# A decoder layer stack on eight cores: attention blocks with the output weights scaled on GpSimd, and layers with a new order of values, norms and maxima

## The chip, the cores and the metric

The kernel runs on the 8 cores of one Trainium2 chip; each core computes one of the 8 sequences of the batch by itself, and no core talks to another. The time is that of the slowest core, in device microseconds. Medians over several executions are compared; the profile is one further execution, read on its slowest core (core 7).

## What is computed

Each core holds a sequence of 128 tokens with 128 features. It passes three stages, each added to its input.

Stage 1 is eight attention blocks with a linear attention, where `fmap(t) = elu(t) + 1`:

```
Q = fmap(x @ Wq + bq);  K = fmap(x @ Wk + bk);  value = x @ Wv + bv
KV = sum_s K * value;   Ksum = sum_s K            # one number per feature
Z = 1 / (Q * Ksum + 1e-6);  V = Q * KV * Z
x = ln(gelu(V @ Wo + bo) + x);  h = gelu(x @ W1 + b1)
x = ln(gelu(h @ W2 + b2) + x)
```

Stage 2 is one gated cross attention with a context. Stage 3 is six layers of local attention (16 heads of 64 features, a window of 32 tokens back) with a gated feed-forward part:

```
q, k, v = split(shift(x) @ Wqkv);  q = rot(l2norm(q) * qs);  k = rot(l2norm(k) * ks)
p = softmax(8 * q k^T + window mask);  x = (p v) @ Wo + x
x = a * gelu(gate) @ W2 + b2 + x      # a, gate from shift(x), layer norm, W1
```

## The kernel before, in words

Everything is written out by hand: each of the five engines has its own list of instructions, in the order in which the program issues them, and waits for semaphores that other engines raise. There is no planner; an engine that waits holds up everything behind the wait on that engine. SyncE issues all transfers; weights of the layers stream in behind the blocks.

**A block** (`attn_block`, one on each engine). Tokens lie along the free dimension, features on partitions. TensorE multiplies the keys and queries into two PSUM banks (line 316, with biases and a 1 added beforehand, so that the bank holds x + 1), the values (317), a residual (319), and then `fold(n, 0, FILL_V)` (321): in blocks 0 to 3 a number of filler multiplications, in blocks 4 to 7 sixteen multiplications that combine weights for the layers, and two fillers. ScalarE makes the two exponentials (599) and loads the table for the gelu (600). VectorE makes `eluf`, the feature maps `kf` and `qf`, the sum `ksum` beside `kf`, the denominator `den` (782), the sum `kvsum` (784), the reciprocal `rden` (787) and the product `vv` (789). TensorE then multiplies `vv` by Wo (325), ScalarE applies the gelu (602), and a layer norm follows, whose reciprocal root is a power on GpSimd (1016). The feed-forward half of the block is not touched.

**A layer** (`layer` on each engine). The 16 heads go in four quads (0 to 3). For each quad TensorE projects queries and keys into a bank (425; the first quad in two halves, 410 and 414), ScalarE squares them (649), VectorE sums the squares (895) and makes the two products of the rotation (901, 910), GpSimd guards the sums (1046), adds the products (1051) and scales the keys (1057) by an inverse norm that ScalarE makes as a logarithm (656) and an exponential (660). TensorE transposes them (445), ScalarE or VectorE copies them out (671, 933), TensorE writes the window masks (459) and adds the scores (468), VectorE takes row maxima `mx` (923) and from them the offsets `off` (926), ScalarE makes the exponentials with their sums (679). Then the weights are normalised (947 on VectorE, 1063 on GpSimd), transposed (483), copied, and multiplied with the values (502).

The values (435) already contain the output projection: four heads with 128 columns each fill a bank. `V_BANKS` names the banks: quad 0 and quad 2 share bank 6, quad 1 has bank 7, quad 3 bank 1. `S_BANKS` gives the scores of the even quads banks 4 and 5, of the odd quads banks 6 and 7, so that quad 1's masks wait until the values of quads 0 to 2 have been copied (`masks`, 453 to 455).

Of the kernel before, what the change touches and what calls it, by code (L numbers as in the profile page):

```python
# [23 lines left out]
S, D = 128, 128  # L24
# [6 lines left out]
EPS_DEN, EPS_LN1 = 1e-6, 1e-6  # L31
W_K, W_Q, W_V, W_O, W_F1, W_F2, W1_COLS = 0, 128, 256, 384, 512, 1024, 1536
# [3 lines left out]
FILL_V0, FILL_V, FILL_LN = 5, 8, 7  # L36
# [23 lines left out]
V_BANKS = [6, 7, 6, 1]  # L60
S_BANKS = [(4, 5), (6, 7)]
# [72 lines left out]
def program(nc, A):  # L134
    ctx = ExitStack()
    with ctx:
# [19 lines left out]
        ones_row = sb("ones_row", [1, 128])  # L156
        ones_h = sb("ones_h", [1, 128], BF16)
# [17 lines left out]
        ekq, eluf, kqf = (sb(n, [128, 2, S]) for n in ("ekq", "eluf", "kqf"))  # L175
        kf, qf = kqf[:, 0, :], kqf[:, 1, :]
        den, rden, vv, junk, act1, yy = (sb(n, [128, S]) for n in ("den", "rden", "vv", "junk", "act1", "yy"))
# [26 lines left out]
        mx3 = [sb(f"mx3_{i}", [128, 2, 2]) for i in range(QUADS)]  # L204
# [59 lines left out]
        def _(pe):  # L264
# [46 lines left out]
            def attn_block(n):  # L311
# [10 lines left out]
                if n == 0:  # L322
                    pe.wait_ge(sem("w1_in0"), 16)
                pe.wait_ge(sem("vv_ready"), n + 1)
                pe.matmul(ps[3][:, 0:D], vv[:, :], w[:, W_O:W_O + D], start=False, stop=True).then_inc(sem("o_ps"), 1)
# [102 lines left out]
            def values(l, t):  # L428


                if t == 2:
                    pe.wait_ge(*at("v_sb", 0, l))
                if t == 3:
                    pe.wait_ge(*at("ab_ready", 2, l))
                pe.matmul(ps[V_BANKS[t]][:, :], xs[:, :], wvo[:, l, 4 * t:4 * t + 4, :].rearrange("p h f -> p (h f)"),  # L435
                          start=True, stop=True).then_inc(by("v_ps", t), 1)
# [12 lines left out]
            def masks(l, t):  # L449
# [3 lines left out]
                if t == 1:  # L453
                    pe.wait_ge(*at("v_sb", 1, l))
                    pe.wait_ge(*at("v_sb", 2, l))
# [50 lines left out]
            def layer(l):  # L506
# [13 lines left out]
                scores(l, 0)  # L520
                values(l, 2)
                turn_qk(l, 1)
                masks(l, 1)
                scores(l, 1)
                turn_qk(l, 2)
                values(l, 3)
                masks(l, 2)
                scores(l, 2)
                turn_qk(l, 3)
# [55 lines left out]
        def _(act):  # L585
# [28 lines left out]
            act.wait_ge(sem("scratch_made"), 2)  # L614
# [86 lines left out]
            def layer(l):  # L701
# [49 lines left out]
        def _(dve):  # L751
# [17 lines left out]
            def attn_block(n):  # L769
                p = par1[:, n, :]  # L770

                for k in range(2):
                    dve.wait_ge(sem("ekq_sb"), 2 * n + k + 1)
                    e = st.mark(dve.tensor_scalar(eluf[:, k, :], ekq[:, k, :], 1.0, -1.0, ALU.min, ALU.add))
                st.settle(e - 1)
                st.mark(dve.scalar_tensor_tensor(out=kf, in0=eluf[:, 0, :], scalar=1.0, in1=ps[0][:, 0:S], op0=ALU.add,
                                                 op1=ALU.max, accum_out=ksum[:, 0:1]))
                st.settle(e)
                q = st.mark(dve.scalar_tensor_tensor(out=qf, in0=eluf[:, 1, :], scalar=1.0, in1=ps[1][:, 0:S], op0=ALU.add,
                                                     op1=ALU.max))  # L780
                st.settle(q)
                d = st.mark(dve.tensor_scalar(den[:, :], qf, ksum[:, 0:1], EPS_DEN, ALU.mult, ALU.add))
# [377 lines left out]
```

## Time and profile before

| | us |
|---|---|
| median of 3 runs | 302.82 (302.72 to 302.97) |
| profiled execution | 303.21 |
| its span on the slowest core | 301.4 |
| TensorE busy | 261.2 |
| VectorE busy | 180.6 |
| ScalarE busy | 174.5 |
| GpSimd busy | 77.5 |

The span is the time from the first to the last instruction on a core. Busy times of different engines overlap, and TensorE's contains the fillers, so they don't say what sets the end; for that the page follows, from the last instruction back, what released each one. The eight blocks lie between about 8 and 111 us of the span, the six layers between about 129 and 301.

### The profile page before, as it was taken

What the parts mean: (1) busy time and instruction counts of PE and PEld (TensorE: products, weight loads), DVE (VectorE), ACT (ScalarE), POOL (GpSimd) and SP (SyncE); (2) the same over time, 40 slices, a digit from 0 to 9 for tenths busy, and PEclk for the clock granted to TensorE, in tenths of its full rate; (3) what the DMA queues carried; (4) which work ended last, traced back from release to release, by engine and by line L of the source; (5) the groups of instructions that cost most, each with busy time, mean ns of one, the idle gap of its engine ahead of it and who ended that gap; (6) DMA issues with size and microseconds to landing.
All of it is one profiled execution on the core that took longest, in us unless ns stands there. A gap on an engine that the chain in (4) does not pass through costs nothing.

```text
span 301.4 us, 4704 instructions; the slowest of 8 cores (300.2 to 301.4 us)
## 1 busy us (share of the span) xinstructions
PE 261.2 (87%) x1640; PEld 168.3 (56%) x1640; DVE 180.6 (60%) x520; ACT 174.5 (58%) x495; POOL 77.5 (26%) x131
## 2 busy tenths in 40 slices
PE   1988988879888789887999799989989997999796
PEld 0554554557556564444854575466546653854484
DVE  2435435353453533579648954994699379748953
ACT  1333523357466652057856875786678567956772
POOL 1020101201012100256105501740263046105510
PEclk9999999999999999799999999999999999999999
DMA  6999991003334000000005001400220050000000
GB/s 120 268 337 274 281 355 60 1 9 133 139 139 141 0 3 0 0 0 3 1 0 215 0 0 29 185 0 3 94 117 3 0 188 25 1 2 0 0 1 11
DMA packets 4633, 23.65 MB, mean 78 GB/s; under 512 B 897, under 2 KB 1793, under 8 KB 3073
## 3 DMA queue, kind: packets, MB, share of 16 engines
q1 hardware_dynamic: 4610, 23.36, 23.6%
q8 instruction: 13, 0.21, 0.3%
q14 instruction: 10, 0.08, 0.1%
HBM read 23.29 MB, written 0.07 MB: 77 GB/s over the span
## 4 chain that ended last, share of the span: by engine, by line
PE 51%; DVE 27%; ACT 9%; issue 7%; POOL 3%; DMA 2%; SPq 0%; POOLq 0%; DVEq 0%; ACTq 0%
PE ps L274 7%; PE ps L502 6%; PE ps L425 4%; PE ps L468 4%; PE ps L435 3%; DVE mx L923 3%; PE ps L333 3%; PE ps L483 3%; DVE off L926 3%; PE ps L338 3%; PE ps L268 2%; POOL ln_r L1016 2%; DVE wf L901 2%; ACT L740 2%; PE ps L282 2%
## 5 line engine op out<-in xcount | busy, mean ns | idle before, releaser
L274 PE MATMUL ps<-ident_h 128*128 128x512 bf16 x223 | 61.5, 398 | 0.2 <-ACT wvo L593 0.2
L1016 POOL TENSOR_TENSOR ln_r<-mv,minus_half 128x1 f32<-128x1 f32 x25 | 13.8, 553 | 141.4 <-DVE mv L759 141.4
L1051 POOL TENSOR_TENSOR wf<-wf 128x512 f32<-128x512 f32 (+1 forms) x30 | 31.6, 1054 | 5.2 <-DVE wf L910 2.6
L274 PEld LDWEIGHTS ps<-ident_h 128*128 128x128 bf16 x223 | 21.2, 103 | 19.6 <-issue 4.1
L502 PE MATMUL ps<-pt,w 128*128 128x128 f32 x192 | 25.0, 278 | 0.0
L435 PE MATMUL ps<-wvo,xs 128*128 128x512 f32 x48 | 24.2, 606 | 0.0
L502 PEld LDWEIGHTS ps<-pt,w 128*128 128x128 f32 x192 | 22.8, 192 | 0.7
L901 DVE TENSOR_TENSOR wf<-ps,tabs 128x512 f32<-128x512 f32 x36 | 23.0, 678 | 0.0
L794 DVE TENSOR_TENSOR yy<-act,ps 128x128 f32<-128x128 f32 x16 | 4.6, 288 | 28.8 <-ACT act L610 21.1
L425 PE MATMUL ps<-w,xs 128*128 128x512 f32 x36 | 19.0, 610 | 2.0 <-DVE wf L910 2.0
L468 PE MATMUL ps<-qkt 64*128 64x128 f32 x192 | 17.2, 297 | 3.6 <-DVE qkt L933 2.7
L607 ACT ACTIVATE hh<-ps,par 128x128 f32<-128x128 f32 x32 | 9.1, 369 | 18.9 <-PE ps L333 18.9
L923 DVE TENSOR_REDUCE mx<-ps 128x2 f32<-128x256 f32 x48 | 18.0, 416 | 3.4 <-PE ps L468 3.4
L468 PEld LDWEIGHTS ps<-qkt 64*128 64x128 f32 x192 | 12.6, 186 | 13.2 <-ACT qkt L671 8.8
L664 ACT ACTIVATE w<-ps 128x512 f32<-128x512 f32 x24 | 14.4, 601 | 8.0 <-PE ps L435 8.0
L445 PE MATMUL ps<-cst,wf 128*128 128x128 f32 x96 | 15.2, 281 | 4.2 <-POOL wf L1057 4.2
L268 PE MATMUL ps<-cst,xn 128*128 128x128 f32 x25 | 8.4, 334 | 11.6 <-DVE xn L761 6.9
L1057 POOL TENSOR_TENSOR wf<-wf,inv 128x256 f32<-128x256 f32 x24 | 14.7, 613 | 9.3 <-ACT inv L660 8.8
L268 PEld LDWEIGHTS ps<-cst,xn 128*128 128x128 f32 x25 | 3.5, 140 | 23.0 <-DVE xn L761 18.2
L445 PEld LDWEIGHTS ps<-cst,wf 128*128 128x128 f32 x96 | 10.3, 141 | 10.0 <-issue 5.1
L599 ACT ACTIVATE ekq<-ps,minus_one 128x128 f32<-128x128 f32 x16 | 5.1, 364 | 17.8 <-PE ps L316 17.8
L1046 POOL TENSOR_SCALAR ss<-ss 128x4 f32<-128x4 f32 (+1 forms) x24 | 5.6, 234 | 38.0 <-DVE ss L908 33.7
(189 smaller groups left out, 570.5 us busy)
## 6 DMA issues: line engine op xcount, KB each, us to landing
w<-in_w_dram SPq DMA_DIRECT2D x6, 1557.0 KB, 8.4
wf<-in_wf_dram SPq DMA_DIRECT2D x6, 1024.0 KB, 5.8
w<-in_w_dram SPq DMA_DIRECT2D x7, 768.0 KB, 15.3
w<-in_w_dram SPq DMA_DIRECT2D x1, 576.0 KB, 7.0
qks<-in_qk_scale_dram SPq DMA_DIRECT2D x1, 384.0 KB, 22.8
cst<-in_consts_dram SPq DMA_DIRECT2D x1, 320.0 KB, 7.4
w<-in_w_dram SPq DMA_DIRECT2D x1, 192.0 KB, 4.8
tok<-in_x_dram SPq DMA_DIRECT2D x1, 64.0 KB, 2.1
```

Source lines behind the costliest of these rows:

```text
L268: pe.transpose(ps[5][:, 0:S], xn[:, :], ident).then_inc(sem("xnt_ps"), 1)
L274: pe.matmul(ps[bank][:, :].rearrange("p (h t) -> p h t", h=4), ident_h[:, :], ident_h[:, :].unsqueeze(1).to_broadcast([128, 4, 128]), star ...
L425: pe.matmul(ps[(t + 1) % 2][:, :], xs[:, :], w3[l % SLOTS][:, W_QK + 512 * t:W_QK + 512 * t + 512], start=True, stop=True).then_inc(by("qk ...
L435: pe.matmul(ps[V_BANKS[t]][:, :], xs[:, :], wvo[:, l, 4 * t:4 * t + 4, :].rearrange("p h f -> p (h f)"), start=True, stop=True).then_inc(b ...
L445: m = pe.transpose(ps[2 + t % 2][:, 128 * i:128 * i + 128], a3[t][:, 2 * i:2 * i + 2, :].rearrange("p a e -> p (a e)"), ident)
L468: m = pe.matmul(ps[S_BANKS[t % 2][p]][:, S * j:S * j + S], qkt[t % 2][f, j, :], qkt[t % 2][f, 2 + j, :], start=False, stop=True, skip_grou ...
L502: m = pe.matmul(ps[0][:, 0:S], v3[:, 4 * t + h, :], pt3[t % 2][:, h, :], start=False, stop=(t == QUADS - 1 and h == 3))
L901: dve.tensor_tensor(dst[t][:, :, :].rearrange("p (c h) e -> p c h e", c=2), bank, tabs[:, l, i, :, :].unsqueeze(2).to_broadcast([128, 2, 4 ...
L923: st.mark(dve.tensor_reduce(mx3[t][:, p, :], scores, AX.X, ALU.max))
L1016: pool.tensor_tensor(ln_r[:, :], mv[:, 1:2], minus_half[:, :], ALU.pow).then_inc(sem("ln_rstd"), 1)
L1051: pool.tensor_tensor(a, a, b[:, :, ::-1, :], ALU.add).then_inc(by("added", of), 1)
L1057: pool.tensor_tensor(a3[t][:, K_HEADS, :], a3[t][:, K_HEADS, :], inv3[t][:, K_HEADS].unsqueeze(2).to_broadcast([128, 4, DH]), ALU.mult)\
```

## The change

*Blocks.* With eps = 1e-6, V = Q KV / (Q Ksum + eps) is rewritten as KV / Ksum times (1 + r), where r = 1 / (-(Ksum / eps) Q - 1). The factor KV / Ksum is one number per feature, so it goes into the rows of Wo: `wos`. TensorE multiplies ones by `wos` and adds `rden` (now r) times `wos`. GpSimd makes from `ksum` the negative factor `kneg`, a guarded copy `kpos`, its inverse `kinv` by a power, and, once `kvsum` is there, `wos`. ScalarE makes the denominator from `qf` and `kneg`, and loads the gelu's table after that. VectorE makes `kf` straight from the exponential in one instruction, and no longer makes `den` and `vv`. The fillers ahead of the output are two in block 0 (five before) and four in blocks 1 to 3 (eight before); one more stands between the two multiplications.

*Layers.* The values of quad 2 go into bank 1, that of quad 2's projection, as do those of quad 3. They are made after the second transposition, and copied by ScalarE after the first exponentials; quad 1's masks and transposition stand ahead of them. Quad 3's values are made after the third scores. The inverse norms of quad 1 stand ahead of the squares of quad 3, and quad 1's transposed keys are copied ahead of quad 2's inverse norms. The row maxima are written behind the scores in the scores' own PSUM bank, not to SBUF.

```diff
-FILL_V0, FILL_V, FILL_LN = 5, 8, 7
+FILL_V0, FILL_V, FILL_O, FILL_LN = 2, 4, 1, 7
-V_BANKS = [6, 7, 6, 1]
+V_BANKS = [6, 7, 1, 1]
...
@@ TensorE, attn_block @@
                 fold(n, 0, FILL_V if n else FILL_V0)
-                if n == 0:
-                    pe.wait_ge(sem("w1_in0"), 16)
-                pe.wait_ge(sem("vv_ready"), n + 1)
-                pe.matmul(ps[3][:, 0:D], vv[:, :], w[:, W_O:W_O + D], start=False, stop=True).then_inc(sem("o_ps"), 1)
+                pe.wait_ge(sem("wos_ready"), n + 1)
+                pe.matmul(ps[3][:, 0:D], ones_col[:, 0:1].to_broadcast([128, S]), wos[:, :], start=False, stop=False)
+                keep_clock(FILL_O, 5)
+                pe.wait_ge(sem("rden_ready"), n + 1)
+                pe.matmul(ps[3][:, 0:D], rden[:, :], wos[:, :], start=False, stop=True).then_inc(sem("o_ps"), 1)
...
@@ TensorE, values @@
                 if t == 2:
-                    pe.wait_ge(*at("v_sb", 0, l))
+                    pe.wait_ge(*at("ab_ready", 2, l))
                 if t == 3:
-                    pe.wait_ge(*at("ab_ready", 2, l))
+                    pe.wait_ge(*at("v_sb", 2, l))
...
@@ TensorE, masks @@
                 if t == 1:
+                    pe.wait_ge(*at("v_sb", 0, l))
                     pe.wait_ge(*at("v_sb", 1, l))
-                    pe.wait_ge(*at("v_sb", 2, l))
...
@@ TensorE, layer @@
                 scores(l, 0)
+                masks(l, 1)
+                turn_qk(l, 1)
                 values(l, 2)
-                turn_qk(l, 1)
-                masks(l, 1)
                 scores(l, 1)
                 turn_qk(l, 2)
-                values(l, 3)
                 masks(l, 2)
                 scores(l, 2)
+                values(l, 3)
                 turn_qk(l, 3)
...
@@ ScalarE, attn_block @@
+                act.wait_ge(sem("kneg_ready"), n + 1)
+                act.wait_ge(sem("q_ready"), n + 1)
+                act.activation(den[:, :], qf, ACT.Identity, bias=minus_one[:, 0:1], scale=kneg[:, 0:1]).then_inc(sem("den_sb"), 1)
                 act.preload_act_table_set(GELU_TANH_SET)
...
@@ ScalarE, layer @@
                 logs(l, 1, every, 1)
+                inverse_norms(l, 1, every, 1)
                 squares(l, 3)
-                inverse_norms(l, 1, every, 1)
                 logs(l, 2, every, 2)
-                fetch_v(l, 2)
+                fetch_qk(l, 1)
                 inverse_norms(l, 2, every, 2)
-                fetch_qk(l, 1)
                 exps(l, 0)
                 logs(l, 3, every, 3)
+                fetch_v(l, 2)
                 inverse_norms(l, 3, every, 3)
...
@@ VectorE, attn_block, new @@
+                dve.wait_ge(sem("ekq_sb"), 2 * n + 1)
+                dve.scalar_tensor_tensor(out=kf, in0=ekq[:, 0, :], scalar=1.0, in1=ps[0][:, 0:S], op0=ALU.min,
+                                         op1=ALU.max, accum_out=ksum[:, 0:1]).then_inc(sem("ksum_ready"), 1)
+                dve.wait_ge(sem("ekq_sb"), 2 * n + 2)
+                st.mark(dve.tensor_scalar(eluf[:, :], ekq[:, 1, :], 1.0, -1.0, ALU.min, ALU.add))
+                st.settle()
+                dve.scalar_tensor_tensor(out=qf, in0=eluf[:, :], scalar=1.0, in1=ps[1][:, 0:S], op0=ALU.add,
+                                         op1=ALU.max).then_inc(sem("q_ready"), 1)
+                dve.wait_ge(sem("v_ps"), n + 1)
+                dve.wait_ge(sem("ksum_ready"), n + 1)
+                dve.scalar_tensor_tensor(out=junk[:, :], in0=ps[2][:, 0:S], scalar=p[:, P_BV:P_BV + 1],
+                                         in1=kf, op0=ALU.add, op1=ALU.mult, accum_out=kvsum[:, 0:1])\
+                    .then_inc(sem("kvsum_ready"), 1)
+                dve.wait_ge(sem("den_sb"), n + 1)
+                dve.reciprocal(rden[:, :], den[:, :]).then_inc(sem("rden_ready"), 1)
...
@@ VectorE, maxima @@
+                mx = ps[S_BANKS[t % 2][0]][:, MX_COLS:MX_COLS + 4].rearrange("p (c j) -> p c j", c=2)
...
-                    st.mark(dve.tensor_reduce(mx3[t][:, p, :], scores, AX.X, ALU.max))
+                    st.mark(dve.tensor_reduce(mx[:, p, :], scores, AX.X, ALU.max))
...
-                dve.scalar_tensor_tensor(out=off3[t][:, :, :], in0=mx3[t][:, :, :], scalar=-1.0,
+                dve.scalar_tensor_tensor(out=off3[t][:, :, :], in0=mx, scalar=-1.0,
...
@@ GpSimd, new, called at the start of each block @@
+            def scale_wo(n):
+                pool.wait_ge(sem("ksum_ready"), n + 1)
+                pool.tensor_scalar(kneg[:, :], ksum[:, :], -1.0 / EPS_DEN, None, ALU.mult).then_inc(sem("kneg_ready"), 1)
+                pool.tensor_scalar(kpos[:, :], ksum[:, :], KSUM_MIN, None, ALU.max).then_inc(sem("kpos_ready"), 1)
+                pool.wait_ge(sem("kpos_ready"), n + 1)
+                pool.tensor_tensor(kinv[:, :], kpos[:, :], minus_one[:, :], ALU.pow).then_inc(sem("kinv_ready"), 1)
+                if n == 0:
+                    pool.wait_ge(sem("w1_in0"), 16)
+                pool.wait_ge(sem("kinv_ready"), n + 1)
+                pool.wait_ge(sem("kvsum_ready"), n + 1)
+                pool.tensor_scalar(wos[:, :], w1[:, n, W_O:W_O + D], kinv[:, 0:1], kvsum[:, 0:1], ALU.mult, ALU.mult)\
+                    .then_inc(sem("wos_ready"), 1)
```

## Rows read from the trace of the kernel before

**Rows 1.** The page's chain that ended last, shares of the span by engine.

```profile
PE 51%; DVE 27%; ACT 9%; issue 7%; POOL 3%; DMA 2%; SPq 0%; POOLq 0%; DVEq 0%; ACTq 0%
```

**Rows 2.** Chain of waits in block 5: start us, length us, what.

```profile
86.64 0.63 ACT ekq L599 x2
...
89.42 0.36 DVE vv L789
89.82 0.50 PE ps L325 x2
```

**Rows 3.** VectorE's timeline, block 5: start, length, line, operation, out<-in, count.

```profile
87.03 0.48 DVE L774 TENSOR_SCALAR eluf<-ekq 128x128 f32<-128x128 f32 x2 [1.04 <-ACT ekq L599]
87.44 0.28 DVE L776 SCALAR_TENSOR_TENSOR kqf<-eluf,ps 128x128 f32<-128x128 f32 x1
...
88.43 0.95 DVE L787 RECIPROCAL rden<-den 128x128 f32<-128x128 f32 x1
```

**Rows 4.** TensorE's timeline, block 5, fillers behind the fold.

```profile
88.59 0.61 PE L274 MATMUL ps<-ident_h 128*128 128x512 bf16 x2
```

**Rows 5.** Groups by line, whole span: shapes, count, busy us, mean ns, idle before.

```profile
L274 PE MATMUL ps<-ident_h 128*128 128x512 bf16 x223 | 61.5, 398 | 0.2 <-ACT wvo L593 0.2
...
L1016 POOL TENSOR_TENSOR ln_r<-mv,minus_half 128x1 f32<-128x1 f32 x25 | 13.8, 553 | 141.4 <-DVE mv L759 141.4
...
L607 ACT ACTIVATE hh<-ps,par 128x128 f32<-128x128 f32 x32 | 9.1, 369 | 18.9 <-PE ps L333 18.9
...
L1046 POOL TENSOR_SCALAR ss<-ss 128x4 f32<-128x4 f32 (+1 forms) x24 | 5.6, 234 | 38.0 <-DVE ss L908 33.7 <-DVE ss L895 4.2
...
L1035 POOL TENSOR_TENSOR tabs<-cst,qks 128x128 f32<-128x128 f32 x12 | 5.2, 455 | 0.0
...
L1027 POOL CAST winmask_h<-cst 128x128 bf16<-128x128 f32 x1 | 0.3, 339 | 0.0
...
L833 DVE TENSOR_TENSOR gg<-gt,ps 128x4 f32<-128x4 f32 x1 | 0.2, 160 | 0.8 <-PE ps L382 0.8
```

**Rows 6.** ScalarE's timeline, block 5 and the end of layer 1.

```profile
90.35 0.28 ACT L602 ACTIVATE act<-ps 128x128 f32<-128x128 f32 x1 [1.78 <-PE ps L325]
...
184.41 1.28 ACT L740 ACT_TABLE_LOAD   x1
185.71 0.36 ACT L742 ACTIVATE xs<-ps,par 64x128 f32<-64x128 f32 x1
```

**Rows 7.** VectorE's timeline, layer 2.

```profile
193.48 0.76 DVE L923 TENSOR_REDUCE mx<-ps 128x2 f32<-128x256 f32 x2 [0.27 <-PE ps L468]
194.34 1.17 DVE L926 SCALAR_TENSOR_TENSOR off<-mx,inv 128x4 f32<-128x4 f32 x1
...
196.03 1.27 DVE L901 TENSOR_TENSOR wf<-ps,tabs 128x512 f32<-128x512 f32 x2
...
198.08 0.59 DVE L926 SCALAR_TENSOR_TENSOR off<-mx,inv 128x4 f32<-128x4 f32 x1
...
200.95 0.16 DVE L926 SCALAR_TENSOR_TENSOR off<-mx,inv 128x4 f32<-128x4 f32 x1
```

**Rows 8.** GpSimd's timeline, layer 2.

```profile
194.23 1.26 POOL L1051 TENSOR_TENSOR wf<-wf 128x512 f32<-128x512 f32 x1
...
197.39 1.26 POOL L1051 TENSOR_TENSOR wf<-wf 128x512 f32<-128x512 f32 x1 [0.37 <-DVE wf L901]
```

**Rows 9.** TensorE's timeline, layer 2.

```profile
197.63 1.02 PE L435 MATMUL ps<-wvo,xs 128*128 128x512 f32 x2
198.49 0.38 PE L459 MATMUL ps<-winmask_h,ident_h 128*128 128x256 bf16 x2
199.33 0.71 PE L468 MATMUL ps<-qkt 64*128 64x128 f32 x8 [0.45 <-DVE qkt L933]
199.97 0.66 PE L445 MATMUL ps<-cst,wf 128*128 128x128 f32 x4
```

**Rows 10.** ScalarE's timeline, layer 2, copy of the fourth transposition.

```profile
200.66 0.60 ACT L671 ACTIVATE qkt<-ps 128x512 f32<-128x512 f32 x1
```

More of the change, by code:

```diff
@@ L31 @@
 EPS_DEN, EPS_LN1 = 1e-6, 1e-6
+KSUM_MIN = 1e-30
 W_K, W_Q, W_V, W_O, W_F1, W_F2, W1_COLS = 0, 128, 256, 384, 512, 1024, 1536
@@ L59 @@
 NP3 = 9
-V_BANKS = [6, 7, 6, 1]
-S_BANKS = [(4, 5), (6, 7)]
+V_BANKS = [6, 7, 1, 1]
+S_BANKS, MX_COLS = [(4, 5), (6, 7)], 256
 P_BANKS = [2, 3, 2, 3]
@@ L156, in program @@
         ones_row = sb("ones_row", [1, 128])
+        ones_col = sb("ones_col", [128, 1])
         ones_h = sb("ones_h", [1, 128], BF16)
@@ L174, in program @@
         xf, x1 = sb("xf", [128, S]), sb("x1", [128, S])
-        ekq, eluf, kqf = (sb(n, [128, 2, S]) for n in ("ekq", "eluf", "kqf"))
+        ekq, kqf = (sb(n, [128, 2, S]) for n in ("ekq", "kqf"))
         kf, qf = kqf[:, 0, :], kqf[:, 1, :]
-        den, rden, vv, junk, act1, yy = (sb(n, [128, S]) for n in ("den", "rden", "vv", "junk", "act1", "yy"))
+        eluf, den, rden, junk, act1, yy = (sb(n, [128, S]) for n in ("eluf", "den", "rden", "junk", "act1", "yy"))
+        wos = sb("wos", [128, D])
+        kneg, kpos, kinv = (sb(n, [128, 1]) for n in ("kneg", "kpos", "kinv"))
         ksum, kvsum = sb("ksum", [128, 1]), sb("kvsum", [128, 1])
@@ L203, in program @@
         qkt = [sb(f"qkt{i}", [128, 4, S]) for i in range(2)]
-        mx3 = [sb(f"mx3_{i}", [128, 2, 2]) for i in range(QUADS)]
         off3 = [sb(f"off3_{i}", [128, 2, 2]) for i in range(QUADS)]
@@ L612, in attn_block @@
                 fetch_fold(n, 2)
-            act.wait_ge(sem("scratch_made"), 2)
+            act.wait_ge(sem("scratch_made"), 3)
             act.preload_act_table_set(EXP_SET)
@@ L770, in attn_block @@
                 p = par1[:, n, :]
[L772 to L782, printed above, removed]
-                dve.wait_ge(sem("v_ps"), n + 1)
-                st.mark(dve.scalar_tensor_tensor(out=junk[:, :], in0=ps[2][:, 0:S], scalar=p[:, P_BV:P_BV + 1],
-                                                 in1=kf, op0=ALU.add, op1=ALU.mult, accum_out=kvsum[:, 0:1]))
@@ L786, in attn_block @@
-                st.settle(d)
-                st.mark(dve.reciprocal(rden[:, :], den[:, :]))
-                st.settle()
-                dve.scalar_tensor_tensor(out=vv[:, :], in0=qf, scalar=kvsum[:, 0:1], in1=rden[:, :],
-                                         op0=ALU.mult, op1=ALU.mult).then_inc(sem("vv_ready"), 1)
+                dve.wait_ge(sem("ekq_sb"), 2 * n + 1)
+                dve.scalar_tensor_tensor(out=kf, in0=ekq[:, 0, :], scalar=1.0, in1=ps[0][:, 0:S], op0=ALU.min,
+                                         op1=ALU.max, accum_out=ksum[:, 0:1]).then_inc(sem("ksum_ready"), 1)
@@ L807, in _ @@
             dve.memset(minus_one[:, :], -1.0).then_inc(sem("scratch_made"), 1)
+            dve.memset(ones_col[:, :], 1.0).then_inc(sem("scratch_made"), 1)
             dve.memset(ones_row[:, :], 1.0).then_inc(sem("consts_made"), 1)
@@ L1020, in _ @@
             norm_rstd(LN_IN)
+            def scale_wo(n):
[10 more added lines that the diff above has]
+                    .then_inc(sem("wos_ready"), 1)
+            pool.wait_ge(sem("scratch_made"), 3)
             for n in range(BLOCKS):
+                scale_wo(n)
                 norm_rstd(ln_block(n, 0))
```

## The prediction

> **What bounds the kernel now.** I read the list of cores first (eight spans within 1.2 us, granted clock 0.994 to 1.000, so no core is special), then the page's chain of waits by engine [rows 1]: TensorE carries half of the span and VectorE a quarter. The reader is to see there that no single engine is the bound, so that a microsecond counts only where it lies on the chain. Next I followed the chain through one of the eight attention blocks [rows 2] and set VectorE's own timeline of that block beside it [rows 3]; it repeats in all eight, and the reader is to see a serial string: exponentials, VectorE's feature maps, denominator, reciprocal, product, then one multiplication on TensorE and a gelu. Last, one of the six layers, engine by engine [rows 7 to 10]: from the first maxima to the second scores VectorE is what everyone waits for.
>
> The change has two halves that do not touch each other: the blocks (8 times) and the layers (6 times).
>
> **The blocks, part by part.** I work in block 5. The exponentials end at 87.27 (86.64 + 0.63) [rows 2]; the first is there for VectorE at 87.03 [rows 3].
>
> Before, VectorE does two eluf, kf, qf, den, kv, rden, vv; vv ends at 89.78 (89.42 + 0.36), the output multiplication runs 89.82 to 90.32 [rows 2], the gelu starts at 90.35 [rows 6]. That start is what the change moves.
>
> After, there are two strings that meet on TensorE.
>
> VectorE and ScalarE: kf comes straight from the exponential, 87.03 + 0.28 = 87.31, and with it ksum. One eluf, half of the 0.48 pair, to 87.55; qf, priced like kf, 0.28 with 0.03 of hand-over, to 87.86. The denominator moves to ScalarE: 0.37, as for its other 128x128 functions with a per-partition operand [rows 5], to 88.26. kv runs on VectorE beside it and costs nothing; were it not hidden it would be some 0.35. The reciprocal of 0.95 [rows 3] ends at 89.24. vv is gone. If that alone decided, the output would follow 0.54 later (0.04 + 0.50, as before) at 89.78, 0.54 earlier than now.
>
> GpSimd: kneg, kpos, kinv, wos. Its hand-over from VectorE is 0.09: the rotation ends at 197.30 (196.03 + 1.27) [rows 7] and the add that waits for it starts at 197.39 [rows 8]. Two small tensor_scalar at 0.23 each, one power at 0.55 [rows 5]. wos, a 128x128 tensor_scalar with two per-partition scalars, is not in the trace. Below stands the 128x128 cast at 0.34, above the two-input product of that size at 0.46 [rows 5]; I take 0.40, with one large input like the cast and more to compute. The sum: 87.31 + 0.09 + 0.23 + 0.23 + 0.09 + 0.55 + 0.09 + 0.40 = 88.99. By the cheaper end and overlapped small operations it is 88.8; with the dearer end, and kneg held back behind eluf, 89.2.
>
> TensorE: the multiplication of ones with wos waits for that, then one filler, then the multiplication with rden. In blocks 4 to 7 the fold's two fillers run 88.59 to 89.20 [rows 4]; one has 0.40 by its mean [rows 5], so they follow each other at 0.21 and the next can enter at 89.01, about when wos is ready. In blocks 0 to 3 four fillers replace eight (two replace five in block 0); they are off the path while the wait behind them is later. From 88.99: 0.04 + 0.50 for the ones, 0.21 for the filler, 0.25 for the last multiplication (half of 0.50, as it follows without a gap) make 89.99 to 90.00, against 90.32 now [rows 2]: 0.3 us earlier in each block, 8 x 0.3 = 2.4 us. The ends: 0.54 where the reciprocal decides, nothing where wos is ready only at 89.3; below nothing only by rivals 4 and 5.
>
> ScalarE's table load, 1.28 [rows 6], now comes after the denominator instead of after the exponentials: 88.26 to 89.56, with the gelu due at 90.0. It stays hidden with 0.4 to spare, and would be seen from a denominator later than 88.7. In the trace the function behind such a load starts 0.02 after it (184.41 + 1.28 = 185.69, next at 185.71) [rows 6].
>
> The Trainium skill, ScalarE: Activation LUTs, section "What ACT_TABLE_LOAD costs", speaks against this move: it adds a drain of about 1.38 us to a load of 1.283 us, 2.66 us for a switch. By that rule the gelu could start only at 88.26 + 2.66 = 90.92, an estimate from that page, and each block would be 0.6 slower instead of 0.3 faster. The 0.02 in the trace stands against it, so it keeps a small chance among the rivals below.
>
> One more memset on VectorE and one more count for ScalarE to wait for at the start lie in microseconds in which both wait for data. No DMA is moved. GpSimd's wait for the first block's output weights stands ahead of wos in block 0, where TensorE waited for them before; behind it on GpSimd is only that block's first rstd, which comes later anyway.
>
> **The layers, part by part.** I work in layer 2. Four off operations are alike in shape, but the first two take 1.17 and 0.59, and the third 0.16 [rows 7]. The first ends at 195.51 and the second at 198.67, and GpSimd's adds end at 195.49 and 198.65 [rows 8]: each is held until the add is over. Its two tensor inputs both lie in SBUF. After the change the maxima lie in PSUM. A VectorE operation of 128x4 with one input in PSUM and one in SBUF takes 0.160 [rows 5], so PSUM costs nothing by that row, and I take 0.16; the upper end is that the hold stays. Nothing shows a reduction that writes PSUM; 0 to 0.06 each. VectorE's string from the first maxima to the copy of the third quad's transposed keys gets (1.17 - 0.16) + (0.59 - 0.16) = 1.44 shorter, as VectorE did not wait in it for anyone else.
>
> Who is late next? The second scores must be there when the second maxima want them: the rotation ahead of these ends at 197.30 - 1.01 = 196.29. The first scores are there at 193.48, when the first maxima start [rows 7]; behind them TensorE now has the second transposition (0.66), the third quad's values (0.86) and the second scores (0.71) [rows 9], with masks some 2.4, so 195.9; inverse norms ahead of squares serve to have that transposition's keys ready. The third transposition's keys stand on GpSimd behind the guard of the fourth quad's norms, which VectorE makes right after the first off, 1.01 earlier. So the third scores start near 197.9 instead of 199.33 [rows 9].
>
> Then comes the bill: the fourth quad's values, 0.86 of TensorE (197.63 to 198.49) [rows 9], used to lie in the idle time before the third scores and now stand behind them, ahead of the fourth transposition (199.97). That transposition therefore gains 1.44 - 0.86 = 0.58, and ScalarE's copy of it, which starts 0.03 after it ends (199.97 + 0.66 = 200.63, 200.66) [rows 9, 10], gains the same. On it hang the fourth scores, their maxima, the last exponentials and everything after. The copy of the third quad's values moves on ScalarE behind the first exponentials, where ScalarE has time until the second off. Less 0.03 for PSUM writes: 0.55 a layer, 6 x 0.55 = 3.3 us. The ends are 0.58 and, with 0.06 on each of the writes that lie on the path and a copy of values that delays the second exponentials a little, 0.3.
>
> **The sum.** 2.4 + 3.3 = 5.7 us. The profiled execution took 303.21 (span 301.4, 1.8 around it), 0.4 above the median of 302.82; nothing around the span changes. 303.21 - 5.7 = 297.5 for such an execution, 297.1 for the median. I forecast 297.1.
>
> **Rivals.**
> 1. The reciprocal decides in the blocks, not wos: GpSimd's small operations overlap and wos costs 0.3. For it: the two strings come out only 0.2 apart. Against: the ones and the filler still take 0.75 after wos. Gain 8 x 0.54 + 3.3 = 7.6, so 295.2.
> 2. wos comes as late as vv did (89.3): hand-overs from GpSimd to itself, which no row shows, dearer by 0.1 each. Blocks gain nothing; 302.8 - 3.3 = 299.5.
> 3. The layers give little: a wait at the new place of the third quad's values or their copy eats the 0.55. Against: each of them has slack above. 302.8 - 2.4 = 300.4.
> 4. Slower: GpSimd and the long reciprocal cannot run side by side, as off and add cannot. The power starts first (88.0 to 88.5), the reciprocal ends at 89.5 instead of 89.24, wos starts only then, is ready at 90.0, and the output is 1.0 later than in my sum, 0.7 later than now. 8 x 0.7 - 3.3 = 2.3 slower: 305.1. It decides from wos later than 89.3, and outweighs the layers from 89.7. For it: off is held by GpSimd [rows 7, 8]. Against: held operations there have two SBUF inputs, and the reciprocal has one. The Trainium skill, Vector Engine (DVE) Microarchitecture Reference, section 5.1, names copy, cast and tensor_scalar as what runs through both read ports, which would leave the reciprocal out; no row of this trace shows a long reciprocal beside a GpSimd operation.
> 5. Slower: a table load holds ScalarE longer than its 1.28 shows. In the blocks now ScalarE stands idle for 1.78 between load and gelu [rows 6], which could hide it. From the moved load's end at 89.56, 0.8 more would eat the block's gain and 1.78 would cost 1.0 a block; at 1.3, between them, 8 x 0.5 - 3.3 = 0.7 slower, 303.5. Against: the 0.02 behind the load in the layers [rows 6]. The Trainium skill's drain, above, is this.
>
> **How the numbers follow.** Forecast 0.48, rival 1 0.18, rival 2 0.14, rival 3 0.10, rival 4 0.07, rival 5 0.03. A measurement of this kernel tells about 0.2% (0.6 us) from no change. Slower: rivals 4 and 5, 0.10. Same: 0.03, mixtures of 2 with 3. Faster 0.87. The range takes in rival 1 with both halves at their good ends (8 x 0.54 + 6 x 0.58 = 7.8, 295.0) and rivals 2 and 3, each with 0.3 for their own reading: 294.7 to 300.7. What it leaves out is mostly rivals 4 and 5.
>
> **What would show it.** In the changed profile: off at about 0.16 in all four quads (else the hold is still there); the third scores some 1.4 earlier in the layer and the fourth transposition some 0.55 (the price of the moved values); the layer's period 0.55 shorter. In the blocks: gelu 3.4 after the first exponential instead of 3.71; TensorE's last wait there ended by wos or filler (mine) or by rden (rival 1); a reciprocal longer than 0.95, or wos starting only after it, would be rival 4; a gelu that starts right behind the table load, rival 5. The forecast is wrong if either half's period does not shrink.

## The result, and the profile after

| | before | after |
|---|---|---|
| median, measured side by side | 302.79 us (302.72 to 302.97) | 299.38 us (299.30 to 299.45) |
| ratio | | 0.9886, 95% interval 0.9869 to 0.9903 |
| span of the profiled execution, slowest core | 301.4 us | 297.6 us |

The change gains 3.4 us where 5.7 were forecast: the sign is as forecast, and the time lies inside the range, but 40% of the gain is missing. The granted clock is 1.000 on all eight cores, so the time is not hidden there. Of the four executions of experiment 11 one ran in a slower state, in which the cores of one die show a lower granted clock (0.90 to 0.97); it is left out of that experiment's numbers.

The page of the changed kernel, busy times and chain by engine (the chain answers to [rows 1]):

```profile
PE 259.7 (87%) x1649; PEld 169.5 (57%) x1649; DVE 168.4 (57%) x497; ACT 177.2 (60%) x503; POOL 89.4 (30%) x163
...
PE 53%; DVE 24%; ACT 8%; issue 7%; POOL 5%; DMA 2%; SPq 0%; POOLq 0%; DVEq 0%; ACTq 0%
```

The reader is to see that VectorE gave up 12 us of work, while the chain ran through it for only 3% less; GpSimd's share of the chain rose from 3% to 5%. Work taken from one engine came back as a wait for another.

**The layers.** The writing of the next layer's shifted input, xs, marks the end of a layer. ScalarE's timeline of the changed kernel, ends of layers 0, 1 and 2 (start, length, line, operation; the second line answers to the last of [rows 6]):

```profile
155.93 0.36 ACT L750 ACTIVATE xs<-ps,par 64x128 f32<-64x128 f32 x1
...
183.78 0.36 ACT L750 ACTIVATE xs<-ps,par 64x128 f32<-64x128 f32 x1
...
211.64 0.36 ACT L750 ACTIVATE xs<-ps,par 64x128 f32<-64x128 f32 x1
```

The period is 27.86 (211.64 - 183.78 and 183.78 - 155.93 agree to 0.01). Before, the same instruction stood at 157.36, 185.71 and 214.04, a period of 28.33 or 28.35. So a layer gains 0.48, where 0.55 was forecast: 2.9 us in six layers against 3.3.

VectorE's timeline in layer 2 of the changed kernel, against [rows 7]:

```profile
192.43 0.16 DVE L934 SCALAR_TENSOR_TENSOR off<-ps,inv 128x4 f32<-128x4 f32 x1
...
194.30 0.75 DVE L931 TENSOR_REDUCE ps<-ps 128x2 f32<-128x256 f32 x2
195.16 0.16 DVE L934 SCALAR_TENSOR_TENSOR off<-ps,inv 128x4 f32<-128x4 f32 x1
```

And GpSimd's add beside the first of these, against the first of [rows 8]:

```profile
191.69 1.27 POOL L1076 TENSOR_TENSOR wf<-wf 128x512 f32<-128x512 f32 x1
```

The first off lies wholly inside that add (192.43 to 192.59 in 191.69 to 192.96) and takes 0.16 instead of 1.17; the second 0.16 instead of 0.59. The pair of maxima that now writes PSUM takes 0.76 and 0.75; it was 0.76.

TensorE's timeline of the same layer, against [rows 9]:

```profile
184.24 0.67 PE L415 MATMUL ps<-w,xs 128*128 128x256 f32 x2
...
196.01 0.71 PE L473 MATMUL ps<-qkt 64*128 64x128 f32 x8 [0.63 <-DVE qkt L941]
196.66 1.12 PE L440 MATMUL ps<-wvo,xs 128*128 128x512 f32 x2
197.62 0.60 PE L450 MATMUL ps<-cst,wf 128*128 128x128 f32 x4
...
198.91 0.71 PE L473 MATMUL ps<-qkt 64*128 64x128 f32 x8
```

Counted from the layer's first projection (184.24; 186.17 before), the third scores come at 11.77 instead of 13.16, so 1.39 earlier. Then the fourth quad's values stand in the way for 0.96 (196.66 to 197.62), and the fourth transposition comes at 13.38 instead of 13.80: 0.42 is left of the 1.39.

**The blocks.** Block 5 of the changed kernel, in the order TensorE, ScalarE, VectorE, GpSimd (against [rows 2 to 4, 6]):

```profile
87.99 0.60 PE L277 MATMUL ps<-ident_h 128*128 128x512 bf16 x2
88.61 0.49 PE L327 MATMUL ps<-wos,ones_col 128*128 128x128 f32 x2
88.94 0.38 PE L277 MATMUL ps<-ident_h 128*128 128x512 bf16 x1
89.16 0.39 PE L330 MATMUL ps<-wos,rden 128*128 128x128 f32 x2
...
86.03 0.62 ACT L604 ACTIVATE ekq<-ps,minus_one 128x128 f32<-128x128 f32 x2 [0.78 <-PE ps L319]
87.34 0.49 ACT L607 ACTIVATE den<-kqf,minus_one,kneg 128x128 f32<-128x128 f32 x1 [0.68 <-DVE kqf L787]
87.85 1.28 ACT L608 ACT_TABLE_LOAD   x1
89.58 0.28 ACT L610 ACTIVATE act<-ps 128x128 f32<-128x128 f32 x1 [0.45 <-PE ps L330]
...
87.86 0.95 DVE L795 RECIPROCAL rden<-den 128x128 f32<-128x128 f32 x1 [0.35 <-ACT den L607]
...
86.82 0.24 POOL L1033 TENSOR_SCALAR kneg<-ksum 128x1 f32<-128x1 f32 x1 [1.93 <-DVE kqf L782]
87.14 0.21 POOL L1034 TENSOR_SCALAR kpos<-ksum 128x1 f32<-128x1 f32 x1
87.44 0.57 POOL L1036 TENSOR_TENSOR kinv<-kpos,minus_one 128x1 f32<-128x1 f32 x1
88.11 0.45 POOL L1041 TENSOR_SCALAR wos<-w,kinv,kvsum 128x128 f32<-128x128 f32 x1
```

From the first exponential to the gelu it is 3.55 (86.03 to 89.58), and 3.71 before (86.64 to 90.35): 0.16 a block instead of 0.3. The product wos is ready at 88.56 and the ones multiplication starts at 88.61; the reciprocal ends at 88.81 and is waited for by nobody. Blocks 1 to 7 are alike.

**Block 0 is not.** Its TensorE timeline on core 7, first of the changed kernel, then of the kernel before, there with VectorE's `vv` as the last line:

```profile
11.80 0.80 PE L327 MATMUL ps<-wos,ones_col 128*128 128x128 f32 x2 [0.18 <-POOL wos L1041]
12.38 0.63 PE L277 MATMUL ps<-ident_h 128*128 128x512 bf16 x1
12.81 0.63 PE L330 MATMUL ps<-wos,rden 128*128 128x128 f32 x2
13.24 3.12 PE L277 MATMUL ps<-ident_h 128*128 128x512 bf16 x7
```

```profile
10.88 2.31 PE L274 MATMUL ps<-ident_h 128*128 128x512 bf16 x5
12.99 0.64 PE L325 MATMUL ps<-w,vv 128*128 128x128 f32 x2
13.41 2.23 PE L274 MATMUL ps<-ident_h 128*128 128x512 bf16 x7
...
12.15 0.35 DVE L789 SCALAR_TENSOR_TENSOR vv<-kqf,kvsum,rden 128x128 f32<-128x128 f32 x1
```

Here TensorE runs at half its later rate, which the instructions show and the page's row of granted clock doesn't (9 in all 40 slices): the filler occupies it for 0.43 (12.38 to 12.81), in block 5 for 0.22 (88.94 to 89.16), and the seven fillers behind the output take 3.12 instead of 2.23. From the ones to the end of the output it is 1.64 (11.80 to 13.44), against 0.94 in block 5 (88.61 to 89.55). The kernel before lost time here too: on this core `vv` was ready at 12.50, and the output started only at 12.99, behind the five slow fillers. From the first exponential to the gelu the eight cores took 3.88 to 4.40 before (mean 4.18, core 7 4.40), and 4.51 or 4.52 after. The mean over the cores from this block's first exponential to the next block's was 13.13 (12.83 to 13.36) and is 13.58 (13.46 to 13.89): 0.45 lost, where 0.3 was to be gained.

Together: 6 x 0.48 + 7 x 0.16 - 0.45 = 3.55, and 3.4 was measured.

### The profile page after: what moved, and what is told of

The parts are those of the page before. It is cut to its first block, busy times and chain, and to the rows that moved or that the text cites. A ratio compares the mean times of both kernels' runs of the same rounds, so it can differ in the third digit from the quotient of the medians.

```text
span 297.6 us, 4763 instructions; the slowest of 8 cores (296.4 to 297.6 us)
## 1 busy us (share of the span) xinstructions
PE 259.7 (87%) x1649; PEld 169.5 (57%) x1649; DVE 168.4 (57%) x497; ACT 177.2 (60%) x503; POOL 89.4 (30%) x163
## 4 chain that ended last, share of the span: by engine, by line
PE 53%; DVE 24%; ACT 8%; issue 7%; POOL 5%; DMA 2%; SPq 0%; POOLq 0%; DVEq 0%; ACTq 0%
PE ps L277 7%; PE ps L440 5%; PE ps L507 5%; DVE ps L931 4%; PE ps L430 4%; PE ps L473 4%; PE ps L338 3%; PE ps L308 3%; PE ps L343 3%; POOL ln_r L1024 2%; PE ps L271 2%; DVE wf L907 2%; ACT L748 2%; PE ps L285 2%; DVE xn L769 2%
## 5 line engine op out<-in xcount | busy, mean ns | idle before, releaser
L277 PE MATMUL ps<-ident_h 128*128 128x512 bf16 x216 | 60.3, 391 | 0.7 <-DVE gv L878 0.5
L277 PEld LDWEIGHTS ps<-ident_h 128*128 128x128 bf16 x216 | 20.0, 102 | 17.3 <-issue 2.2
L931 DVE TENSOR_REDUCE ps<-ps 128x2 f32<-128x256 f32 x48 | 18.2, 423 | 3.4 <-PE ps L473 3.4
L679 ACT ACTIVATE qkt<-ps 128x512 f32<-128x512 f32 x18 | 10.8, 598 | 10.9 <-PE ps L450 10.6
```

Source lines behind the costliest of these rows:

```text
L277: pe.matmul(ps[bank][:, :].rearrange("p (h t) -> p h t", h=4), ident_h[:, :], ident_h[:, :].unsqueeze(1).to_broadcast([128, 4, 128]), star ...
L931: st.mark(dve.tensor_reduce(mx[:, p, :], scores, AX.X, ALU.max))
```

## The experiments

The runs below stand against a kernel before with medians of 302.72 to 302.84 in their groups. A layer's period is read from three successive writings of xs, as above.

**1. Only the blocks changed.** The layers are put back as they were:

```diff
-V_BANKS = [6, 7, 1, 1]
+V_BANKS = [6, 7, 6, 1]
...
-                mx = ps[S_BANKS[t % 2][0]][:, MX_COLS:MX_COLS + 4].rearrange("p (c j) -> p c j", c=2)
+                mx = mx3[t][:, :, :]
...
-                masks(l, 1)
-                turn_qk(l, 1)
                 values(l, 2)
+                turn_qk(l, 1)
+                masks(l, 1)
```

(and so on for the places of the other steps.)

> The changed blocks with the layers as before (banks, order, maxima in SBUF). By the two traces the layer's period shrank by 0.48 us and the whole stretch up to the layers by 0.9. Theory (the layers carry the gain, 6 x 0.48 = 2.9): 302.3 us. Rival (the blocks carry it, and the layers' share is spent elsewhere): about 300.

Measured: 302.18 (301.88 to 302.63), ratio 0.9982 (0.9973 to 0.9991). The blocks give 0.66 us, not 2.4; the rest of the 3.4, some 2.8, is the layers'. The traces' reading (7 x 0.16 - 0.45 = 0.67) holds.

**2. Changed blocks, maxima in PSUM, but the old banks and the old order of the layers.** The same edit without the line of `mx`, so that PSUM maxima are the one change in the layers.

> The changed blocks, and of the layers' change the maxima in PSUM alone: banks, waits and order of values, norms and copies as before. Theory (the maxima in PSUM make the whole gain of 1.4 per layer, and the fourth quad's values behind the third scores give 0.97 of it back): off at 0.16 everywhere, the fourth transposition over 1 us earlier than in the kernel before, layer period about 27.2 to 27.4 against 27.86, 295.5 to 297. Rival (the order is what lets the gain through, because the second masks wait for the copy of the third quad's values): period 27.9 to 28.2, 299.5 to 301.5.

Measured: 295.50 (295.45 to 296.12), ratio 0.9766 (0.9750 to 0.9783); the layer's period 27.27. So the new order of the layers, with the banks and waits that belong to it, does not help them: it costs 3.9 us, 0.6 a layer. TensorE's timeline of this kernel in layer 2, which begins at 182.71:

```profile
192.31 0.71 PE L473 MATMUL ps<-qkt 64*128 64x128 f32 x8
...
193.45 1.02 PE L440 MATMUL ps<-wvo,xs 128*128 128x512 f32 x2
...
194.79 0.71 PE L473 MATMUL ps<-qkt 64*128 64x128 f32 x8
195.44 0.66 PE L450 MATMUL ps<-cst,wf 128*128 128x128 f32 x4
...
196.78 0.71 PE L473 MATMUL ps<-qkt 64*128 64x128 f32 x8
```

The reader is to see that the fourth quad's values (193.45) are done before the third scores could start anyway: VectorE's copy of the keys that these need lasts until 194.74. They cost nothing there. The third scores come at 12.08 of the layer, 0.31 later than in the changed kernel; but the fourth transposition follows them at once, at 12.73 instead of 13.38, and the fourth scores come at 14.07 instead of 14.67. The second scores, too, are 0.6 later than in the changed kernel (9.60 against 9.00): what the new order wins there is more than given back behind the third scores.

**3. The changed kernel with its maxima back in SBUF.**

```diff
-                mx = ps[S_BANKS[t % 2][0]][:, MX_COLS:MX_COLS + 4].rearrange("p (c j) -> p c j", c=2)
+                mx = mx3[t][:, :, :]
```

> The changed kernel with the maxima back in SBUF, all else as changed. Theory (off is held by GpSimd's adds): the first off held from 192.4 to 192.98 and the second to the end of the next add, about 0.55 + 0.6 per layer, third scores 1.1 later, layer period about 29.0, 306, which is slower than the kernel before. Rival (the order brings the gain and the hold is hidden behind other waits): 299.4 to 301.

Measured: 311.04 (310.88 to 311.36), ratio 1.0274 (1.0259 to 1.0290). The hold is back; VectorE's and GpSimd's timelines of layer 2:

```profile
196.28 0.55 DVE L935 SCALAR_TENSOR_TENSOR off<-mx,inv 128x4 f32<-128x4 f32 x1
...
199.40 0.59 DVE L935 SCALAR_TENSOR_TENSOR off<-mx,inv 128x4 f32<-128x4 f32 x1
```

```profile
195.55 1.27 POOL L1077 TENSOR_TENSOR wf<-wf 128x512 f32<-128x512 f32 x1
...
198.71 1.26 POOL L1077 TENSOR_TENSOR wf<-wf 128x512 f32<-128x512 f32 x1 [0.37 <-DVE wf L908]
```

Both end with their adds, as before: 196.83 with 196.82, 199.99 with 199.97. So it is the place of the maxima, and nothing else in the change, that frees off. The size is more than expected, and the granted clock says why. Table by stretch (us, busy us of TensorE, weight load, VectorE, ScalarE, GpSimd, granted clock, DMA share, GB/s):

```profile
140.00:150.00 10.00, 9.47 (x64) 7.39 (x65) 5.96 (x18) 7.20 (x29) 1.22 (x2) 0.83 0.00 1
```

In two of the three layers read TensorE fell to the lower of its levels (1.2 of 2.4 GHz) for about a third of such a stretch: a mean of 0.83. These layers took 30.4 and 30.2; the third, at a granted clock of 1.00, took 28.63. That is 0.77 more than in the changed kernel, 4.6 us in six layers, and is an estimate of the price of the hold itself. The rest of the 11.7, some 7 us, belongs to the clock as far as these layers tell; all eight cores show it in all four executions (0.972 to 0.983 over the span), and the other three layers have such a stretch too (0.87, 0.83 and 0.83). Ahead of the third scores TensorE stood idle for 1.32 instead of 0.63 (read in layer 2), but layer 2 is the one without the fall, so the longer wait goes along with it and is not shown to be its cause.

**4. The fourth quad's values ahead of the third scores,** all else as changed:

```diff
                 turn_qk(l, 2)
                 masks(l, 2)
+                values(l, 3)
                 scores(l, 2)
-                values(l, 3)
```

> The changed kernel with the fourth quad's values ahead of the third scores (behind their masks) instead of behind them. They wait there for the copy of the third quad's values, which ended at 195.5 in layer 2. Theory (0.97 of TensorE between the third scores and the fourth transposition is what eats the gain): third scores 0.5 later, fourth transposition 0.45 earlier, period about 27.45, 297.0. Rival (the third scores' delay passes through their maxima to the third exponentials): no gain, 299.4 to 301.

Measured: 297.74 (297.54 to 297.83), ratio 0.9833 (0.9818 to 0.9848); period 27.57. By the period that is half of what lies between the changed kernel and experiment 2: 0.29 of 0.59 a layer. TensorE in layer 2, which begins at 183.56:

```profile
194.89 1.12 PE L440 MATMUL ps<-wvo,xs 128*128 128x512 f32 x2 [0.19 <-ACT w L672]
195.94 0.71 PE L473 MATMUL ps<-qkt 64*128 64x128 f32 x8
```

Of the other half, 0.30, a wait of 0.19 is in the brackets, which give the idle time before an instruction and what ended it: the values can start only when ScalarE has copied the third quad's values out of bank 1, which both now share. They start at 194.89, and the third scores at 195.94, though VectorE had their keys ready at 195.27. In experiment 2, with the old banks, the fourth quad's values do not wait, and they stand ahead of the masks instead of behind them. That the shared bank costs the 0.19 is read from this wait; no run changed the bank alone, and the remaining 0.11 has no run of its own.

**5. No filler between the two output multiplications.**

```diff
-FILL_V0, FILL_V, FILL_O, FILL_LN = 2, 4, 1, 7
+FILL_V0, FILL_V, FILL_O, FILL_LN = 2, 4, 0, 7
```

> The changed kernel without the filler between the two output multiplications. In block 5 of the changed kernel wos is ready at 88.56, the ones run from 88.61, the filler from 88.94, the rden multiplication from 89.16, while rden is ready at 88.81. Theory (wos and what TensorE puts behind it decide): rden's multiplication starts at 88.94, gelu 0.2 earlier in each block, 3.35 instead of 3.55 after the first exponential, in the first block (slower TensorE) 0.4; 299.4 - 1.8 = 297.6. Rival (the reciprocal decides): 299.4, no change.

Measured: 298.58 (297.41 to 299.58), ratio 0.9850 (0.9809 to 0.9891). Blocks 1 to 7 do as expected: exponential to gelu 3.36 instead of 3.55. GpSimd and TensorE in block 5:

```profile
88.48 0.45 POOL L1041 TENSOR_SCALAR wos<-w,kinv,kvsum 128x128 f32<-128x128 f32 x1
...
88.99 0.49 PE L327 MATMUL ps<-wos,ones_col 128*128 128x128 f32 x2
89.32 0.41 PE L330 MATMUL ps<-wos,rden 128*128 128x128 f32 x2
```

wos still ends the wait (88.93, ones at 88.99), and the filler's 0.2 behind it is gone. But block 0 took from 13.05 to 15.50 on the eight cores, 15.5 on two of them, and the four times fall in two pairs 2 us apart. The two slow cores reach the gelu after 4.10 like the other six; the two us lie behind it, where the feed-forward half still runs at the lower rate (the eight multiplications of its first product take 2.08 on core 0 and 1.16 on core 2). Why two cores stay slow for so long was not found.

**6. kneg on ScalarE instead of GpSimd,** so that GpSimd has three operations ahead of the ones multiplication, not four.

```diff
+                act.wait_ge(sem("ksum_ready"), n + 1)
+                act.activation(kneg[:, :], ksum[:, :], ACT.Copy, scale=-1.0 / EPS_DEN).then_inc(sem("kneg_ready"), 1)
...
-                pool.tensor_scalar(kneg[:, :], ksum[:, :], -1.0 / EPS_DEN, None, ALU.mult).then_inc(sem("kneg_ready"), 1)
```

> The changed kernel with kneg made by ScalarE (idle between its exponentials and the denominator) instead of GpSimd, so that kpos, kinv and wos start 0.32 earlier (0.24 and a gap of 0.08). Theory (GpSimd's four operations in a row decide the blocks): wos at 88.24 instead of 88.56, and the multiplications behind it then meet the reciprocal's end at 88.81: gelu 0.2 earlier in each block, 297.9. Rival (the reciprocal or the fillers decide): 299.4. If the extra wait on ScalarE puts the denominator later: slower than 299.4.

Measured: 297.78 (297.27 to 298.03), ratio 0.9834 (0.9818 to 0.9849); exponential to gelu 3.36. GpSimd, VectorE, TensorE and ScalarE in block 5:

```profile
86.03 0.45 POOL L1042 TENSOR_SCALAR wos<-w,kinv,kvsum 128x128 f32<-128x128 f32 x1
...
86.10 0.95 DVE L797 RECIPROCAL rden<-den 128x128 f32<-128x128 f32 x1 [0.35 <-ACT den L609]
...
86.67 0.38 PE L327 MATMUL ps<-wos,ones_col 128*128 128x128 f32 x2
...
87.10 0.49 PE L330 MATMUL ps<-wos,rden 128*128 128x128 f32 x2
...
86.08 1.28 ACT L610 ACT_TABLE_LOAD   x1
87.63 0.28 ACT L612 ACTIVATE act<-ps 128x128 f32<-128x128 f32 x1 [0.27 <-PE ps L330]
```

wos is ready at 86.48, a fifth of a microsecond before it is used; now the reciprocal (until 87.05) ends the last wait, and the output starts 0.05 behind it. The filler ahead of the output is over at the same moment; experiment 9 does without it and has the same 3.36, so it is the reciprocal that decides here. In the changed kernel it was GpSimd's string of four and what TensorE put behind it (experiment 5), and 0.35 a block is what the reciprocal's string allows. Block 0 comes back as well (13.19 in the mean, 4.20 to the gelu).

**7. Three fillers in block 0 instead of two** (one execution), to close the gap of 0.18 ahead of the ones there.

```diff
-FILL_V0, FILL_V, FILL_O, FILL_LN = 2, 4, 1, 7
+FILL_V0, FILL_V, FILL_O, FILL_LN = 3, 4, 1, 7
```

> The changed kernel with three fillers in the first block instead of two, so that TensorE has no gap (0.18) ahead of the ones. In the eight cores the first block takes 13.46 to 13.89 from its exponential to the next block's (mean 13.58), before 12.85 to 13.35 (mean 13.12). Theory (the gap lets TensorE stay longer at the lower of its two rates, 0.43 for a filler instead of 0.22): the first block 0.2 to 0.5 shorter. Rival (what costs is the ones and the filler at the lower rate, ahead of rden): the first block 0.2 longer, by half of the extra filler.

One execution, 298.89. Block 0 takes 13.46 in the mean (12.77 to 13.98; 13.58 with two). Six of the eight cores still need 4.52 to the gelu, without the gap, so the gap is not the cause. The other two need 3.82; on them TensorE had its higher rate by then (the filler of core 0 takes 0.21, 11.83 to 12.04). Whether the third filler helps can't be told from one execution.

**8. Five fillers in block 0,** as the kernel before had them (one execution).

```diff
-FILL_V0, FILL_V, FILL_O, FILL_LN = 2, 4, 1, 7
+FILL_V0, FILL_V, FILL_O, FILL_LN = 5, 4, 1, 7
```

> The changed kernel with the five fillers of before in the first block. Two fillers: first block 13.46 to 13.89 (mean 13.58) over eight cores; three: 12.77 to 13.98 (mean 13.46); before, with five: 12.83 to 13.36 (mean 13.13). Theory (with more full-width fillers in a row TensorE reaches its higher rate before the output multiplications): mean about 12.9, the gelu 3.6 to 4.1 after the exponential instead of 4.5. Rival (when it reaches that rate does not depend on these fillers): the output two to three slow fillers later, about 0.9, mean 14.2.

One execution, 299.71; block 0 takes 13.95 (13.57 to 14.21), and 4.61 to 5.25 from exponential to gelu. The theory that too few fillers cost block 0 its rate falls: at the lower rate fillers are themselves the cost.

**9. What the runs pointed to, together:** experiment 2's layers, experiment 6's kneg, no filler between the output's multiplications, three in block 0.

> The changed blocks with kneg on ScalarE, no filler between the two output multiplications and three in the first block; of the layers' change only the maxima in PSUM, with the order and banks of before (as in the run with the old order, 295.5). Theory (the reciprocal then decides the blocks, 0.2 each; the first block 0.3 more): 295.5 - 1.9 = 293.6. Rival (a longer stand of TensorE ahead of the output lowers its clock, or wos never decided): 295.5 or more.

Measured: 293.50 (293.41 to 293.67), ratio 0.9695 (0.9680 to 0.9711). This beats the kernel before by 9.2 us and the changed one by 5.9. Block 0 takes 12.88 (12.57 to 12.93). Its output there, on TensorE:

```profile
11.71 0.64 PE L327 MATMUL ps<-wos,ones_col 128*128 128x128 f32 x2
12.13 0.63 PE L330 MATMUL ps<-wos,rden 128*128 128x128 f32 x2
12.56 1.84 PE L277 MATMUL ps<-ident_h 128*128 128x512 bf16 x7
```

The ones and the output follow each other, and the seven fillers behind take 1.84: the higher rate came during them, earlier than in the changed kernel (3.12).

**10. The same with five fillers in block 0.**

> The combined kernel (293.5) with five fillers in the first block instead of three. Theory of the fillers: its first block 12.92 becomes 12.6 or less, 293.2. Rival: two slow fillers of 0.43 stand in the way, 13.4 to 13.8, 294.2.

Measured: 294.34 (294.08 to 294.79), ratio 0.9725 (0.9707 to 0.9742); block 0 13.46 (13.14 to 13.78). Two fillers more cost 0.6 in block 0 and 0.8 in the time. This repeats experiment 8's answer in four executions.

**11. The kernel before with its maxima in PSUM, and nothing else.**

```diff
-                    st.mark(dve.tensor_reduce(mx3[t][:, p, :], scores, AX.X, ALU.max))
+                    st.mark(dve.tensor_reduce(mx[:, p, :], scores, AX.X, ALU.max))
...
-                dve.scalar_tensor_tensor(out=off3[t][:, :, :], in0=mx3[t][:, :, :], scalar=-1.0,
+                dve.scalar_tensor_tensor(out=off3[t][:, :, :], in0=mx, scalar=-1.0,
```

> The kernel before, blocks and layers, with one edit: the row maxima written to PSUM behind the scores. Theory (this edit makes the layers' whole gain, 1.07 per layer as in the run with the old order, and does not need the changed blocks): 302.8 - 6.4 = 296.4. Rival (part of that run's gain came from the blocks, or from the banks): 298 to 300.

Measured: 296.90 (296.73 to 297.21), ratio 0.9806 (0.9790 to 0.9823), with a period of 27.26. This one edit is worth 5.9 us, more than the whole change.

## Why the prediction was part right, part wrong

Right, and shown by a run: off is 0.16 with its maxima in PSUM, and the hold comes back when they go back (experiment 3). Writes to PSUM by a reduction cost nothing that can be read. The third scores came 1.39 earlier (1.44 forecast). The bill for the fourth quad's values was named at the right place. For a reduction that writes PSUM 0 to 0.06 was allowed; the distance from the maxima to their off grew by 0.01 (0.86 to 0.87 for the first).

**The layers: a term mis-sized, and a question not asked.** The values were priced at 0.86, their spacing in the old place; behind the third scores they take 0.96. With the 0.05 less ahead of them that is 0.42 at the fourth transposition and 0.48 at the layer's end, for a forecast of 0.55. The larger miss does not show in the number: the prediction took the bill as the price of the change, and the step "the bill: the fourth quad's values" never asked what the maxima alone would give. They give 1.07 a layer (28.33 to 27.26, experiment 11). The new order turns this into 0.48: it takes the fourth quad's values out of a wait for VectorE, where they were free, and puts them on the path. Half of the loss of 0.59 came back when they were put ahead of the third scores again (experiment 4), and 0.19 of the rest is the wait for the shared bank.

**The blocks: the step "wos at 88.99".** Its string from ksum on was forecast at 1.68 and took 1.83 (86.73 to 88.56): the product took 0.45 and not 0.40, and between kneg and kpos lay 0.08 where nothing had been set; the other gaps were 0.09 or 0.10 as forecast. With ksum 0.03 later after the first exponential, wos came 0.18 later than forecast, and 0.16 of 0.33 remained. The part behind wos was right as a sum: 1.02 to the gelu, 1.03 forecast. The 0.18 is more than half of the 0.3 by which rival 2 had wos late, and like there a part of it is GpSimd's hand-over to itself.

**The same, the denominator.** Forecast at 0.37 from functions with one per-partition operand; this one has two, and takes 0.49. It was not on the path in the changed kernel, but its 0.12 is most of what cut rival 1's prize from 0.54 to 0.35 (experiment 6). The Trainium skill, ScalarE: Activation LUTs, section "What ACT_TABLE_LOAD costs", prices an activation as 186 ns, 0.833 ns for each element, and 93 ns for each pointer operand; for 128 elements and two operands an estimate from that page is 0.48, and the trace agrees with 0.49.

**Block 0: the step "8 x 0.3".** The prediction put all eight blocks in one sum and let the fillers of block 0 be "off the path". What it left out is that TensorE runs at half its rate there (a filler takes 0.43, not 0.22). Behind wos stand three multiplications, and from the ones to the gelu they take 1.68 (11.80 to 13.48) instead of the 0.97 of block 5. The kernel before had paid for the low rate only in part: on core 7 the output began 0.49 after `vv` was ready, held up by the five fillers; on core 1 the fillers had sped up in time (five in 2.00), and it began 0.21 after. So the change costs 0.11 to the gelu on core 7 (4.40 to 4.51) and 0.63 on core 1 (3.88 to 4.51), 0.34 in the mean of the eight cores. The rest of the 0.45 lies behind the gelu: on core 7 the seven fillers there take 3.12, not 2.23. That the multiplications ahead of the output are a cost is shown by runs: without the filler the gelu comes after 4.10 (experiment 5), and two more fillers cost 0.6 (experiment 10). Why the rate rises later in the changed kernel stays open, as do the two slow cores of experiment 5.

**The rivals that said slower.** Rival 4 (GpSimd and the long reciprocal exclude each other) did not come: the reciprocal runs 87.86 to 88.81 at its old 0.95, beside the end of the power (87.44 to 88.01, 0.57 against a mean of 0.55) and all of wos (88.11 to 88.56, 0.45). The Trainium skill, Vector Engine (DVE) Microarchitecture Reference, section 5.1, names copy, cast and tensor_scalar, and not the reciprocal, for the mode in which both read ports serve one tensor, and the trace agrees. Rival 5 (the load holds longer than it shows) did not come either: in experiment 6 the load ends at 87.36 (86.08 + 1.28) and the gelu starts at 87.63, released by TensorE. The Trainium skill, ScalarE: Activation LUTs, section "What ACT_TABLE_LOAD costs", adds a drain of about 1.38 us to the load at every switch to another set. The traces do not agree: there is no such time ahead of the load (the denominator ends at 87.83, the load starts at 87.85) nor behind it (0.27 in experiment 6, and 0.02 in the layers).

**The sum.** Of the 2.3 us missing, blocks 1 to 7 account for 7 x 0.14 = 1.0, block 0 for 0.75 (0.3 not gained, 0.45 lost), and the layers for 6 x 0.07 = 0.4: 2.1 together. That rival 2's 299.5 lies next to the measured 299.4 is chance: it had 3.3 from the layers and nothing from the blocks, and they gave 2.8 and 0.66.

## What to carry to other kernels

When a change bundles the removal of a stall with a new order that is to make use of it, price the removal alone first: here it was worth 5.9 us alone and, together with the order, 2.8. Work of an engine that sits in a wait is free at that place; before moving it, read in the timeline what it would stand in front of. And a sum over repeated stages needs its first one looked at by itself: a stage in which TensorE's rate is not yet up prices every added multiplication at double.

## What the runs showed of the hardware

A VectorE operation on four elements per partition was held for up to 1.0 us by a GpSimd add that was already running, only because both of its inputs lay in SBUF; with one in PSUM all 24 of them in the changed kernel took 0.16, those inside such an add too. The Trainium skill, SBUF — State Buffer, section "SBUF: two separate sides", has this rule: an exclusive lock between a VectorE operation with two SBUF inputs and a GpSimd operation that reads SBUF. The trace agrees, with 1.17 and 0.59 against 0.16.

Not expected was how much a clock can add to a stall: in experiment 3 the loss per layer was 0.77 at a granted clock of 1.00 and some 2.4 in the layers whose ten-microsecond stretch had 0.83 (30.3 against 27.86).

Nor was it that block 0 differs so much between cores of one launch, 12.77 to 13.98 in experiment 7 and 13.05 to 15.50 in experiment 5, with the same instructions on each.
